# Experts' stage: batch sums in two PSUM banks by parity, and the experts' output biases added to the shared sums ahead of the first batch

**Trace summary.** How to read it: one execution, slowest core, us unless ns; L and a number is a source line. 1 busy time by engine, 2 the same in 40 slices (tenths; PEclk the granted TensorE clock), 3 DMA queues, 4 the chain that set the end, 5 groups by cost and what they waited for, 6 DMA issues and landing times. The chain is left out here.

```text
span 1342.7 us, 31678 instructions
## 1 busy us (share of the span) xinstructions
PE 1243.6 (93%) x9674; PEld 819.2 (61%) x9674; DVE 1028.8 (77%) x1993; ACT 970.7 (72%) x2077; POOL 857.2 (64%) x1676
## 2 busy tenths in 40 slices
PE   4899999999999999999999999999995577999997
PEld 4566666656656665666566666666653465776775
DVE  3678878878878887788788778877872874788887
ACT  3677777777877876777778778777873575877875
POOL 2677677766767775776667677766755664444443
PEclk8899999999999999999999999999998698999999
DMA  5000000000000000000000000000002003344440
GB/s 137 2 2 1 1 2 2 2 4 2 2 4 2 2 2 4 2 2 2 4 1 2 4 2 2 2 1 2 2 1 80 1 1 84 82 101 90 91 98 27
DMA packets 36564, 28.63 MB, mean 21 GB/s; under 512 B 8720, under 2 KB 34584, under 8 KB 36376
## 3 DMA queue, kind: packets, MB, share of 16 engines
q1 hardware_dynamic: 35192, 25.99, 8.2%
q10 hardware_dynamic: 1184, 0.40, 0.1%
HBM read 24.16 MB, written 2.23 MB: 20 GB/s over the span
## 5 line engine op out<-in xcount | busy, mean ns | idle before, releaser
L714 ACT ACTIVATE probs<-bank,neg_max 128x512 f32<-128x512 f32 x512 | 347.3, 684 | 223.7 <-DVE neg_max L836 216.6
L836 DVE TENSOR_REDUCE neg_max<-bank 128x1 f32<-128x512 f32 x512 | 329.6, 685 | 141.7 <-PE bank L533 140.1
L573 PE MATMUL bank<-probsT,qkv 128*64 128x512 f32 x1024 | 275.6, 617 | 0.9 <-DVE oT L853 0.9
L533 PE MATMUL bank<-operands 64*128 64x512 f32 x1536 | 249.0, 429 | 1.8 <-ACT probs L714 0.7
L549 PEld LDWEIGHTS T<-ident,probs 64*128 64x128 f32 x4096 | 168.3, 139 | 47.0 <-issue 21.4
L503 PEld LDWEIGHTS bank<-operands,hT_h 128*128 128x128 f32 x254 | 48.1, 190 | 209.1 <-issue 206.4
L549 PE MATMUL T<-ident,probs 64*128 64x64 f32 x4096 | 171.3, 223 | 3.9 <-issue 3.0
L1646 POOL TENSOR_TENSOR hid_l<-gated,hid_h 128x512 fp32r<-128x512 f32 x64 | 89.1, 1392 | 121.4 <-ACT hid_h L1563 121.4
L533 PEld LDWEIGHTS bank<-operands 64*128 64x128 f32 x1536 | 125.4, 186 | 64.1 <-issue 39.9
L987 POOL TENSOR_TENSOR sq<-qkv 128x256 f32<-128x256 f32 x252 | 149.9, 614 | 12.2 <-ACT qkv L693 12.2
L842 DVE COPY probsT<-T 128x1024 f32<-128x1024 f32 x128 | 155.6, 1216 | 0.2
(11 more groups left out here) (243 smaller groups left out, 2338.4 us busy)
## 6 DMA issues: line engine op xcount, KB each, us to landing
probsT<-gate_scratch SPq DMA_DIRECT2D x64, 256.0 KB, 4.8
out<-x_all SPq DMA_DIRECT2D x8, 256.0 KB, 2.3
probsT<-in_L_ffn_fc_w SPq DMA_DIRECT2D x1, 1024.0 KB, 9.0
raw<-in_L_attn_Wq SPq DMA_DIRECT2D x1, 512.0 KB, 4.5
raw<-in_L_attn_Wk SPq DMA_DIRECT2D x1, 512.0 KB, 7.4
raw<-in_L_attn_Wv SPq DMA_DIRECT2D x1, 512.0 KB, 8.6
raw_o<-in_L_attn_Wo SPq DMA_DIRECT2D x1, 512.0 KB, 8.8
probsT<-in_L_ffn_sh_w SPq DMA_DIRECT2D x2, 256.0 KB, 2.8
```

Of the source, the lines that this page charges most:

```text
L533: last = nc.tensor.matmul(s_bank(hp, 2 * pair + head)[:], own[rows, q, toks], own[rows, k], start=((q, k) == (QH, KH)), stop=(q == QL))
L573: last = nc.tensor.matmul(O_BANK[rows, :], qkv[:, hp % 4, j, cols], probsT[:, hp % 2, head, j], start=(j == 0), stop=(j == NT - 1), skip_g ...
L714: nc.scalar.activation(probs[:, i % 4], s_bank(hp, i)[:], ACT.Exp, bias=neg_max[:, i:i + 1], accum_out=row_sum[:, hp % 2, i:i + 1]).then_i ...
L836: nc.vector.reduce_max(neg_max[:, i:i + 1], s_bank(hp, i)[:], AX.X, negate=True).then_inc(max_done, 1)
```

**Old kernel.**

| what | us |
|---|---|
| time before, median of 3 runs (1343.9 to 1346.37) | 1345.61 |
| the profiled execution's own time | 1344.5 |
| its span | 1342.7 |
| mean granted clock of TensorE, share of full speed | 0.975 |
| busy PE, DVE, ACT, POOL over the span | 1243.6, 1028.8, 970.7, 857.2 |
| first product of the shared expert's stage starts at | 1043.86 |
| first product of the experts' stage starts at | 1126.57 |
| TensorE busy in 1235 to 1260, a stretch of 25 us | 23.77 |
| TensorE busy in 1060 to 1070, a stretch of 10 us | 2.60 |

**Task.**

```python
def _L0_ffn_ref(x, proj_w, proj_b, expert_bias, fc1_w, fc1_b, fc2_w, fc2_b, sh1_w, sh1_b, sh2_w, sh2_b):
    B, T, C = (4, 256, 128)
    E, K = (8, 2)
    EH, SH = (256, 512)
...
    N = Bx * Tx
    xf = x.reshape(N, Cx)
...
    cap = _capacity(N, K)
    assigned = pair_e[None, :] == jnp.arange(E)[:, None]
    wmat = jnp.where(assigned, pair_w[None, :], -jnp.inf)
    kept_w, kept_pair = jax.lax.top_k(wmat, cap)
...
    h = jax.nn.gelu(jnp.einsum('ecd,ehd->ech', xe, fc1_w) + fc1_b[:, None, :], approximate=False)
    oe = jnp.einsum('ech,edh->ecd', h, fc2_w) + fc2_b[:, None, :]
    contrib = oe * kept_w[..., None]
    y = jnp.zeros((N, Cx), x.dtype).at[kept_tok.reshape(-1)].add(contrib.reshape(-1, Cx))
    sh = jax.nn.gelu(xf @ sh1_w.T + sh1_b, approximate=False) @ sh2_w.T + sh2_b
    return ((sh + y) * FC_MULT).reshape(Bx, Tx, Cx)
```

**Modification.**

- The batches' sums alternate between two banks, by the batch's parity; the loops over the batches of TensorE and VectorE are unrolled by two. The first `down` product of a batch begins the sum, and waits for `add_shared` of the batch before the last one instead of that of the last.
- The eight bias products of 512 columns, the load of `gate_cols` and its clearing, and the padded biases are gone. Instead fc2_b is loaded 16 times, once for each span of eight partitions, and GpSimd masks it with `own_span` to four tiles `b2_span`, after its chunks of the shared stage. VectorE makes the mask in two small operations at the start of the router.
- Ahead of the batches TensorE makes eight products of 32 rows by 256 columns from `gatesT` into four banks (part 0), and VectorE adds the four banks to `shared`; after the first four `up` TensorE makes eight more (part 1), and VectorE adds these too. The first gated tile comes behind both on VectorE.

```diff
--- before.py
+++ after.py
@@ -1063,22 +1063,24 @@
             down_h = sb("down_h", [P, TILES, P], F32R)
             down_l = sb("down_l", [P, TILES, P], F32R)
             up_bias = sb("up_bias", [P, TILES])
-            b2_pad = sb("b2_pad", [P, C])
+            SPANS = P // E
+            PER_ROWS = 32 // E
+            b2_span = sb("b2_span", [P, PER_ROWS, C])
             gatesT = sb("gatesT", [P, ROUTE])
-            gate_cols = sb("gate_cols", [P, T])
             shared = h2_all
             act_out = sb("act_out", [P, 4, N])
             hid_h = sb("hid_h", [P, 4, N], F32R)
             hid_l = sb("hid_l", [P, 4, N], F32R)
             gT2_copied = sem("gT2_copied")
-            cols_zero = sem("cols_zero")
+            b2_made = sem("b2_made")
             gate_scratch = nc.dram_tensor("gate_scratch", [P, ROUTE], F32).ap()
             scratch_rows = gate_scratch.rearrange("(t e) k -> e t k", e=E)
 
             with ExitStack() as scope2:
                 sb, pb, sem = alloc(scope2)
                 s_bias = sem("s_bias")
-                s_zero = sem("s_zero")
+                s_bias2 = sem("s_bias2")
+                spans_made = sem("spans_made")
                 s_wt = sem("s_wt2")
                 s_wh = sem("s_wh2")
                 s_wl = sem("s_wl2")
@@ -1119,6 +1121,9 @@
                 rev_i = rt_tile("rev_i", (P, E), I32)
                 ones = rt_tile("ones", (P, ROUTE))
                 apart = rt_tile("apart", (P, P), I32)
+                span_of = rt_tile("span_of", (P, PER_ROWS), I32)
+                own_span = rt_tile("own_span", (P, PER_ROWS))
+                b2_all = rt_tile("b2_all", (P, C))
                 same = rt_tile("same", (P, P))
                 earlier = rt_tile("earlier", (P, P))
 
@@ -1185,19 +1190,20 @@
                     def _(sp):
                         sp.dma_start(up_bias[:, 0:SHT], sh1_b.rearrange("(r p) -> p r", p=P)).then_inc(s_bias, 16)
                         sp.dma_start(up_bias[:, SHT:], fc1_b.rearrange("e (r p) -> p (e r)", p=P)).then_inc(s_bias, 16)
-                        sp.wait_ge(s_zero, 1)
-                        sp.dma_start(b2_pad[0:E, :], fc2_b).then_inc(s_bias, 16)
-                        sp.wait_ge(s_bias, 48)
+                        for t in range(SPANS):
+                            sp.dma_start(b2_all[t * E:(t + 1) * E, :], fc2_b).then_inc(s_bias2, 16)
+                        sp.wait_ge(s_bias, 32)
+                        sp.wait_ge(s_bias2, 16 * SPANS)
 
                     @block.gpsimd
                     def _(pool):
-                        nc.gpsimd.memset(b2_pad[:], 0.0).then_inc(s_zero, 1)
                         nc.gpsimd.iota(rev_i[:], pattern=[[-1, E]], base=E, channel_multiplier=0).then_inc(consts, 1)
                         nc.gpsimd.memset(ones[:], 1.0).then_inc(consts, 1)
                         pool.wait_ge(consts, 2)
                         nc.gpsimd.affine_select(out=earlier[:], in_=ones[:, 0:P], compare_op=ALU.is_gt, fill=0.0,
                                                 base=0, pattern=[[1, P]], channel_multiplier=-1).then_inc(consts, 1)
                         nc.gpsimd.iota(apart[:], pattern=[[1, P]], base=P, channel_multiplier=-1).then_inc(consts, 1)
+                        nc.gpsimd.iota(span_of[:], pattern=[[-E, PER_ROWS]], base=P, channel_multiplier=1).then_inc(consts, 1)
                         def split_group(j):
                             pool.wait_ge(s_wh, 2 * j + 2)
                             dst, hi, full, _ = weight_group(j)
@@ -1215,8 +1221,13 @@
                         low_h2(pool, B - 1)
                         for j in range(FIRST_GROUPS):
                             split_group(j)
-                        nc.gpsimd.memset(gate_cols[:], 0.0).then_inc(cols_zero, 1)
                         chunks(pool, chunk)
+                        pool.wait_ge(spans_made, 1)
+                        pool.wait_ge(s_bias2, 16 * SPANS)
+                        for j in range(PER_ROWS):
+                            last = nc.gpsimd.tensor_tensor(b2_span[:, j], b2_all[:], own_span[:, j:j + 1].to_broadcast([P, C]),
+                                                           ALU.mult)
+                        last.then_inc(b2_made, 1)
 
                     @block.tensor
                     def _(pe):
@@ -1327,7 +1338,7 @@
                         high_h2(B - 1)
                         for j in range(FIRST_GROUPS):
                             high_group(j)
-                        act.wait_ge(s_bias, 48)
+                        act.wait_ge(s_bias, 32)
 
                         nc.scalar.activation(gelu_warm[:], up_bias[:, 0:1], ACT.Gelu)
                         chunks(act, chunk)
@@ -1353,11 +1364,13 @@
                         link(nc.vector.tensor_scalar(digit_u[:], cand_u[:], 2, None, ALU.logical_shift_right))
                         link(nc.vector.tensor_copy(less_u, digit_u[:]))
                         link(nc.vector.memset(thr_u, 0))
-                        dve.wait_ge(consts, 4)
+                        dve.wait_ge(consts, 5)
                         link(nc.vector.tensor_copy(rev[:], rev_i[:]))
                         link(nc.vector.tensor_scalar(apart[:], apart[:], E - 1, None, ALU.bitwise_and))
                         link(nc.vector.tensor_scalar(same[:], apart[:], 0.0, None, ALU.is_equal))
                         link(nc.vector.tensor_tensor(earlier[:], earlier[:], same[:], ALU.mult))
+                        link(nc.vector.tensor_scalar(span_of[:], span_of[:], E * (PER_ROWS - 1), None, ALU.bitwise_and))
+                        nc.vector.tensor_scalar(own_span[:], span_of[:], float(E), None, ALU.is_lt).then_inc(spans_made, 1)
                         rev_all = rev[:].unsqueeze(1).to_broadcast([P, TT, E])
 
 
@@ -1443,9 +1456,13 @@
             LAG = 4
             gated = sb("gated", [P, 4, N])
             mod3 = sb("mod3", [P, 2])
-            H_BANK, Y_BANK, Z_BANK = bank[0:4], bank[4], bank[6]
+            H_BANK, Y_BANKS, Z_BANK = bank[0:4], [y[:] for y in bank[4:6]], bank[6]
+            BIAS_BANKS = [y[:] for y in bank[4:8]]
+            BIAS_SETS = B // len(BIAS_BANKS)
+            assert SPANS == 2 * B and len(BIAS_BANKS) * PER_ROWS == SPANS and BIAS_SETS * 2 == PER_ROWS == 4
             gT2_out = sem("gT2_out")
-            gT2_in = sem("gT2_in")
+            bias_ready = sem("bias_ready")
+            bias_added = sem("bias_added")
             rows_in = [sem(f"rows_in{e}") for e in range(E)]
             ysum_done = sem("ysum_done")
             up_ready = sem("up_ready")
@@ -1467,6 +1484,14 @@
                 with engine.Fori(1, B) as b:
                     batch(b)
 
+            def over_pairs(engine, batch):
+
+                batch(0, 0)
+                batch(1, 1)
+                with engine.Fori(1, B // 2) as h:
+                    for parity in range(2):
+                        batch(2 * h + parity, parity)
+
             def none_before(b):
                 return isinstance(b, int) and b == 0
 
@@ -1494,8 +1519,6 @@
                     sp.dma_start(gate_scratch, gatesT[:]).then_inc(gT2_out, 16)
                     sp.wait_ge(gT2_out, 16)
                     load_gates(0, 0)
-                    sp.wait_ge(cols_zero, 1)
-                    sp.dma_start(gate_cols[0:E].rearrange("e (t k) -> e t k", k=ROUTE), scratch_rows).then_inc(gT2_in, 16)
                     for e in range(1, E):
                         load_gates(0, e)
                     batch(1, False)
@@ -1515,19 +1538,28 @@
                         nc.tensor.matmul(o, up_l[:, w], h2_h[:, cols], start=False, stop=False)
                         nc.tensor.matmul(o, up_h[:, w], h2_l[:, cols], start=False, stop=True).then_inc(up_ready, 1)
 
-                    def down(b, k):
+                    def down(b, parity, k):
                         if k == 0:
-
-                            after(pe, ysum_done, b)
                             if none_before(b):
-                                pe.wait_ge(gT2_in, 16)
-                            nc.tensor.matmul(Y_BANK[:], b2_pad[:], gate_cols[:, bass.ts(b, N)], start=True, stop=False)
+                                pe.wait_ge(bias_added, B)
+                            after(pe, ysum_done, b - 1)
                         pe.wait_ge((lo_even, lo_odd)[k % 2], ET // 2 * b + k // 2 + 1)
-                        w = SHT + k
-                        nc.tensor.matmul(Y_BANK[:], down_h[:, w], hid_h[:, k % 4], start=False, stop=False)
-                        nc.tensor.matmul(Y_BANK[:], down_l[:, w], hid_h[:, k % 4], start=False, stop=False)
-                        nc.tensor.matmul(Y_BANK[:], down_h[:, w], hid_l[:, k % 4], start=False,
+                        w, out = SHT + k, Y_BANKS[parity]
+                        nc.tensor.matmul(out, down_h[:, w], hid_h[:, k % 4], start=(k == 0), stop=False)
+                        nc.tensor.matmul(out, down_l[:, w], hid_h[:, k % 4], start=False, stop=False)
```

(51 more changed lines are left out.)

**After the run.** About level: a run takes 0.42% less time than it did.

The changed kernel takes 1338.88 us (median of 6 runs, 1337.94 to 1341.7), the kernel before beside it 1345.48 us. The ratio is 0.9958, 95% interval 0.9948 to 0.9968: 6.6 us less by the medians, a clear but small gain, and less than half of the 15.5 us forecast.

A forecast was written before the change was run, and what follows sets the result against it. The prediction took TensorE to set the pace in the experts' batches, with VectorE close behind. It summed 13 at the borders + 3.5 in the router - 1 for the opening = 15.5 us saved, 1330 us, range 1325 to 1336.

The forecast's parts named there:

- The border's price: Border of two experts' batches: costs 2.3 us of TensorE time, 1.2 idle for `add_shared`, the rest bias product; seven borders, 16 us.
- VectorE's slack: Experts' batches: VectorE has 3.6 us of slack in 25 and gives back 0.3 to 0.5 at each border, leaving 13 us.
- The router: Clearing of `gate_cols` on GpSimd, under which `same` took 4.63 us: 3.5 us saved after the new mask operations' cost.
- what is saved there moves the end: Router: its chain ends in `ranked`, for which TensorE idles 8.75 us, so the 3.5 us saved shorten the kernel.
- The opening: Before the first gated tile: bias products and adds nearly fit into 7.97 us of idle time if products overlap; costs 1 us.
- The rival: Experts' batches and opening: VectorE limits shorter batches, borders give nothing, opening costs 7 us, router saves 3.5: 1349 us; no chance given.

**Why the prediction was wrong.**

The direction held; the size was off by more than a factor of two, and the measured 1338.88 us lies above the range that ended at 1336.

**What bounded the time.** After the change TensorE no longer sets the pace of the experts' batches; VectorE does, together with GpSimd, which blocks it. A batch takes 24.34 us. With VectorE's low parts cut to half their columns it took 22.79 us and the kernel 1324.57; with GpSimd's low parts cut to a quarter, 22.79 us and 1324.69. Both are TensorE's own pace (in 100 us of these runs it was busy 100 and waited for no low part), reached by relieving the one engine or the other. Halving VectorE's low parts also makes each of them ready 0.27 us sooner, so that run doesn't fully part VectorE's load from the lateness of its low parts; but TensorE's waits for GpSimd's low parts went with it too, though GpSimd's operations still took 1.40 us on average. TensorE's removed time beyond 1 us per batch could therefore not be gained.

**The border's price was right.** The forecast took 2.3 us of TensorE time per border from the steps of its products (4.66 us for ten steps of 0.23). After the change the same ten steps take 2.33 us.

**The step that failed: VectorE's slack.** The forecast said that VectorE had 3.6 us of slack in 25, with nothing taken from it, and would give back 0.3 to 0.5 us at each border. It gave back 1.34 us: batches went from 25.33 to 24.34 us, and all batches together brought 6.6 us where the sum had 13.
- VectorE can't use all of its slack. Its operations stand in order behind ScalarE's and in front of TensorE's, in a ring of four tiles, and TensorE waited for low parts six times in each batch when VectorE was busy 93% of the time. The forecast had nearly left room for this: in its batches of 23.3 to 23.5 us the 21.7 us of work that VectorE had before would have been 92 to 93%.
- VectorE's work isn't a fixed amount, and this is what the forecast missed. Its busy time per batch went from 21.7 to 22.6 us for the same work. At 93% busy 21.7 us fit into a batch of 23.3, and 22.6 into one of 24.3 (an estimate from these three numbers). What grew is the product with the gate: 0.69 us on average with GpSimd's operations cut, but 1.01 us before the change and 1.08 after. As many of them as before met a GpSimd operation, 32 of the 64 of four batches. These took 1.32 us on average before and 1.45 after, and the other 32 took 0.68 in both. Two things lengthened their wait: the GpSimd operations that they met had grown from 1.38 to 1.45 us, and the gated ones began 0.55 instead of 0.61 us after these. The Trainium skill says in "SBUF — State Buffer", "Who interferes with whom", that a VectorE operation with two inputs in SBUF contends with a GpSimd operation that reads SBUF, and that the one that issues first has the shared ports for its whole instruction while the other is blocked. The trace agrees: a gated operation that came 0.63 us into a 1.61 us GpSimd operation took 1.53 us, and ended 0.55 us behind it. The kernel before had shown it too, in a mean of 984 ns over all gated operations against a fastest of 677; over its batches (shortest, median and longest in ns):

```profile
L1624 DVE TENSOR_TENSOR gated<-probsT,act_out x104: 677/804/1639, 1165.8 to 1329.0; 128x512 f32<-128x512 f32 x104
```

**The two parts don't add.** Taking away 1.2 us of idle time and about 1 us of bias product per border looked like two gains. With two banks alone, the bias product still in place, the kernel took 1338.31 us and a batch 24.33 us; with the biases ahead but one bank, 1338.31 us and 24.50 us; with both, 1338.88 us and 24.34 us. Set beside these what TensorE alone would take, its own 22.79 us plus what the border holds it up in that kernel (an estimate from durations of the traces): 25.1 us before (2.33 at the border; measured 25.33), 24.2 with one bank (1.39), 23.7 with two banks and the bias product (0.87), 22.8 with both. Either part alone already brings TensorE below the 24.3 us that VectorE and GpSimd allow, so the second one brings next to nothing. With one bank TensorE waited 1.2 us at each border, and the batch was only 0.16 us longer: there VectorE caught up.

**The router: right cause, too large.** The forecast was 3.5 us, from a small VectorE operation that took 4.63 us under the clearing of 3.52 us on GpSimd. It fell to 1.19 us, and the chain's sigmoid part starts 4.1 us earlier than before (6.0 us after attention's last part, 10.2 before). But 2.2 us were given back on the way to the ranking, most of it because the end of the chain now runs beside GpSimd's work of the shared stage where it ran beside its idle time before: three operations of 256 columns that took 0.42 to 0.43 us each took 0.94, 1.37 and 0.91. The stretch got 2.0 us shorter. With the clearing put back it was 28.9 us again instead of 27.0. Of these 2.0 us, 0.5 were lost again before the experts' stage began, so the forecast's "what is saved there moves the end" was only three quarters true here. From the ranking to that stage it was 59.2 and 59.3 us in the two kernels that keep the bias products in the batches, and 59.6 to 60.3 in the five with the biases ahead; why isn't traced.

**The opening: about right.** The forecast charged 1 us for sixteen products and eight adds ahead of the first gated tile. The first gated tile starts 0.6 us later, counted from TensorE's first work of the stage, and the first `add_shared` 0.2 us. Eight products of 32 rows took 1.08 us. The Trainium skill has in "TensorE: Matmul & The Clock Gate", "Measured speedup vs the span model", 3.07 as the measured speedup of four products of 32 rows and 512 columns side by side. The trace is near it: here the bias product of 512 columns on all rows held up TensorE by 0.87 us, so eight of half the width would take 3.5 us (an estimate from that duration), 3.2 times the 1.08 us measured.

**The sum.** Forecast: 13 at the borders, 3.5 in the router, minus 1. In the two profiles: 6.6 in the batches, 1.5 up to the experts' stage, minus 0.2 in the opening, that is 7.9 us behind attention. The medians differ by 6.6 us. The unchanged attention ended 1.7 us later in this profile than in that of before, and between 1037.0 and 1042.3 us in the profiles of these kernels, a scatter whose cause stays open.

**The rival** that VectorE limits the shorter batches so that borders give nothing was the right mechanism at too high a price: the limit lay 1 us below the old batch, and not at it; and the opening, which it had at 7 us, cost 0.2.

**What to carry to other kernels.**

Before pricing time taken off the busiest engine, ask how far the second one can follow, and measure its limit by a run that relieves it: here two runs with less work on VectorE or GpSimd gave 14 us more, where the change gave 6.6. Where VectorE and GpSimd both read two tensors from SBUF, take a mean far above the shortest duration as a sign of blocking, and don't carry it over as a fixed price: it went from 1.01 to 1.08 us when the batches got 1 us shorter, but fell to 0.92 in the still shorter batches with half of VectorE's low parts, so it isn't the density of the stage alone that sets it. Idle time at a border that lets a nearly full engine catch up is almost free; removing it alone or with another wait gives no more than the distance to that engine's limit.

**What the runs showed of the hardware that I had not expected.**

- A GpSimd clear of 4096 columns (3.51 us), which reads no tensor, held a VectorE tensor_scalar of 128 columns for 4.63 us, where it takes 1.19 us beside a shorter GpSimd operation. A VectorE operation with one SBUF input isn't safe from GpSimd as such.
- The clearing held this VectorE operation although it began 1.0 us later than the operation. When the operation began, GpSimd was at a subtraction that ended as the clearing began, and the operation ended 0.08 us behind the clearing: it waited through both.
- A gated operation took 0.68 to 0.69 us when it was first, also where GpSimd began during it. When it came second it ended 0.55 us behind GpSimd's operation in each of the 33 cases of 100 us, and took 1.23 to 1.64 us. With GpSimd's operations cut to a mean of 0.56 us none took more than 0.694. `add_shared` has one input in PSUM and took 0.68 to 0.69 us in every batch, but it never began during a GpSimd operation, so that says nothing about its being safe.
- Removing a blocked operation's blocker moves the blocking: the router's chain got 4.1 us ahead and lost 2.2 us again, most of it to the next GpSimd operations.
